# Long convolution with the products as the stationary operand and the Toeplitz rows moving

### What does this kernel compute?

```python
def _L1_xattn_ref(v, k, bias, x1, x2, num_heads):
    vr = v.reshape(B, H, num_heads, L)
    x1r = x1.reshape(B, H, num_heads, L)
    x2r = x2.reshape(B, H, num_heads, L)
    kv = vr[:, :, :, None, :] * x2r[:, :, None, :, :]
    k_f = jnp.fft.rfft(k.astype(jnp.float32), n=fft_size)
    y = jnp.fft.irfft(jnp.fft.rfft(kv, n=fft_size) * k_f[None, :, None, None, :], n=fft_size)[..., :L]
    skip = bias.astype(jnp.float32).reshape(H, num_heads)[None, :, :, None, None]
    y = y + kv * skip
    out = jnp.einsum('bhijl,bhil->bhjl', y, x1r)
    return out.reshape(B, D, L)
...
x = x + _L1_xattn_ref(_layernorm(x, axis=-1), L1_xattn_k, fside_S2_0, ctx_2048, ctx_2048, 8)
```

### What was edited?

The operands of the convolution matmul change places: the 128 products of one pair of batches are stationary, and the rows of the Toeplitz matrix (up to 512 times) move. So a result has (batch, i, j) on partitions and time along the row. The weighing reads x repeated eight times over the rows, which four DMAs per kernel bring from DRAM. The sum over i is a matmul with a 0/1 matrix `pick`. ScalarE copies the sum out, a DMA stores it to DRAM, and it is loaded tile by tile and added to the residual: eight tiles beside the later kernels, eight after the last. The skip term is worked out per tile, for 16 tiles next to the first 16 kernels, with a matmul that sums groups of eight channels. The flip matmuls go: normalization writes its result backwards, and `ctx_rows` holds only the backwards x. GpSimd makes the products as before, and ScalarE and VectorE order their work anew. The core of the diff follows, without the lines that are taken out, which the kernel above shows.

```diff
+        SLOTS, XSLOTS, BACKS, YBANKS = 4, 2, 4, 5
+        PAIRS, SPLIT = B // 2, TC - 1
+        x_spread = sb("x_spread", [P, XSLOTS, PAIRS, T])
+        prod = sb("prod", [P, 2, PAIRS, T])
+        summed = sb("summed", [P, 2, T])
+        y_ps = ctx.enter_context(nc.psum_tensor("c_y", [P, YBANKS, T], F32))
+        sum_ps = ctx.enter_context(nc.psum_tensor("c_sum", [P, 2, T], F32))
...
         @block.sync
...
+            def spread(h):
+                if h >= XSLOTS:
+                    sp.wait_ge(prod_done, PAIRS * (h - XSLOTS + 1))
+                for pair in range(PAIRS):
+                    src = bass.AP(ctx_heads.tensor, (B * h + 2 * pair) * NH * T, [[T, 2 * NH], [0, NH], [1, T]])
+                    sp.dma_start(x_spread[:, h % XSLOTS, pair, :], src).then_inc(spread_landed[h % XSLOTS], 16)
...
+            def store_rows(h):
+                sp.wait_ge(sum_taken, h + 1)
+                sp.dma_start(conv_rows[h, :, :], summed[:, h % 2, :]).then_inc(rows_stored[h // HALF_H][h % 2], 16)
+            def load_back(n):
+                if n % HALF_TILES == 0:
+                    for par in range(2):
+                        sp.wait_ge(rows_stored[n // HALF_TILES][par], 16 * HALF_H // 2)
+                if n >= BACKS:
+                    sp.wait_ge(back_added, n - BACKS + 1)
+                b, cc = divmod(order[n], CC)
+                src = bass.AP(conv_rows.tensor, (cc * HALF_H * P + 32 * (b // 2) + NH * (b % 2)) * T, [[P * T, HALF_H], [T, NH], [1, T]])
+                sp.dma_start(back[:, n % BACKS, :], src).then_inc(back_landed[n % BACKS], 16)
...
+            for h in range(H):
+                if h + XSLOTS < H:
+                    spread(h + XSLOTS)
+                if h + SLOTS < H:
+                    load_k(h + SLOTS)
+                    load_x(h + SLOTS)
+                if h:
+                    store_rows(h - 1)
+                if h + 2 < TILES:
+                    load_tile(h + 2)
+                if 0 <= h - BACK_AT < HALF_TILES:
+                    load_back(h - BACK_AT)
+            store_rows(H - 1)
+            for n in range(HALF_TILES, TILES):
+                load_back(n)
...
         @block.scalar
...
+            def take_sum(h):
+                act.wait_ge(sum_full, h + 1)
+                if h >= 2:
+                    act.wait_ge(rows_stored[(h - 2) // HALF_H][h % 2], 16 * ((h - 2) % HALF_H // 2 + 1))
+                act.activation(summed[:, h % 2, :], sum_ps[:, h % 2, :], ACT.Copy).then_inc(sum_taken, 1)
...
+            for h in range(H):
+                if h + 1 < H:
+                    high(h + 1, 0)
+                    high(h + 1, 1)
+                if h:
+                    take_sum(h - 1)
+                if h + 1 < TILES:
+                    normalize_again(h + 1)
+                if h + 1 < H:
+                    high(h + 1, 2)
+            take_sum(H - 1)
...
         @block.vector
...
+                backwards = ln.normed[:, n % 2, :].rearrange("p (tc l) -> p tc l", tc=TC)[:, :, ::-1]
+                t = order[n]
+                dve.tensor_scalar(backwards, residual[:, t, :].rearrange("p (tc l) -> p tc l", tc=TC), ln.meanvar[:, t, 0:1], ln.rstd[:, t:t + 1],
+                                  ALU.subtract, ALU.mult).then_inc(ln.norm_done, 1)
...
+            def low_last(h):
+                dve.wait_ge(hi_done, SPLIT * (h + 1))
+                dve.tensor_tensor(kv_lo[:, h % 2, SPLIT - 1, :], kv[:, h % 2, SPLIT - 1, :], kv_hi[:, h % 2, SPLIT - 1, :].bitcast(F32),
+                                  ALU.subtract).then_inc(lo_last, 1)
+            def weigh(h, pair):
+                unit = PAIRS * h + pair
+                if pair == 0:
+                    dve.wait_ge(spread_landed[h % XSLOTS], 64 * (h // XSLOTS + 1))
+                    if h >= 2:
+                        dve.wait_ge(sum_full, h - 1)
+                dve.wait_ge(y_full, unit + 1)
+                dve.tensor_tensor(prod[:, h % 2, pair, :], y_ps[:, unit % YBANKS, :], x_spread[:, h % XSLOTS, pair, :], ALU.mult).then_inc(prod_done, 1)
+            def weigh_again(n):
+                dve.wait_ge(again_done, n + 1)
+                dve.wait_ge(tile_landed[n % 2], 16 * (n // 2 + 1))
+                if n >= 2:
+                    dve.wait_ge(eights_full, n - 1)
+                dve.scalar_tensor_tensor(inner[:, n % 2, :], again[:, n % 2, :], skip[:, order[n] % CC:order[n] % CC + 1], ctx_tile[:, n % 2, :],
+                                         ALU.mult, ALU.mult).then_inc(inner_done, 1)
+            def weigh_skip(n):
+                dve.wait_ge(eights_full, n + 1)
+                if n:
+                    dve.wait_ge(skip_added, n)
+                dve.tensor_tensor(outer_skip[:, :], skip_ps[:, :], ctx_tile[:, n % 2, :], ALU.mult).then_inc(outer_done, 1)
+            def add_skip(n):
+                dve.wait_ge(outer_done, n + 1)
+                tile = residual[:, order[n], :]
+                dve.tensor_tensor(tile, outer_skip[:, :], tile, ALU.add).then_inc(skip_added, 1)
+            def add_back(n):
+                if n == 0:
+                    dve.wait_ge(skip_added, TILES)
+                dve.wait_ge(back_landed[n % BACKS], 16 * (n // BACKS + 1))
+                tile = residual[:, order[n], :]
+                dve.tensor_tensor(tile, back[:, n % BACKS, :], tile, ALU.add).then_inc(back_added, 1)
+            low_last(0)
+            for h in range(H):
+                weigh(h, 0)
+                if h < TILES:
+                    weigh_again(h)
+                weigh(h, 1)
+                weigh(h, 2)
+                if h + 1 < H:
+                    low_last(h + 1)
+                if h < TILES:
+                    weigh_skip(h)
+                weigh(h, 3)
+                if h < TILES:
+                    add_skip(h)
+                if 0 <= h - BACK_AT - 1 < HALF_TILES:
+                    add_back(h - BACK_AT - 1)
+            for n in range(HALF_TILES, TILES):
+                add_back(n)
...
         @block.tensor
...
+            def convolve(h, pair):
+                unit, slot = PAIRS * h + pair, h % SLOTS
+                y = y_ps[:, unit % YBANKS, :]
+                cols = slice(pair * P, (pair + 1) * P)
+                if pair == 0:
+                    pe.wait_ge(k_landed[slot], 32 * (h // SLOTS + 1))
+                if unit >= YBANKS:
+                    pe.wait_ge(prod_done, unit - YBANKS + 1)
+                for mc in range(SPLIT):
+                    if pair == 0:
+                        if mc < SPLIT - 1:
+                            pe.wait_ge(lo_done, (SPLIT - 1) * h + mc + 1)
+                        else:
+                            pe.wait_ge(lo_last, h + 1)
+                    for k, (part, products) in enumerate(((0, kv_hi), (1, kv_hi), (0, kv_lo))):
+                        pe.matmul(y[:, mc * P:T], products[:, h % 2, mc, cols], toeplitz[:, slot, part, 0:T - mc * P],
+                                  start=(mc == k == 0), stop=False)
+                if pair == 0:
+                    pe.wait_ge(kv_done, TC * (h + 1))
+                pe.matmul(y[:, SPLIT * P:T], kv[:, h % 2, SPLIT, cols], diagonal[:, slot, :], start=False, stop=True).then_inc(y_full, 1)
+            def sum_up(h):
+                pe.wait_ge(prod_done, PAIRS * (h + 1))
+                if h >= 2:
+                    pe.wait_ge(sum_taken, h - 1)
+                for pair in range(PAIRS):
+                    mm = pe.matmul(sum_ps[32 * pair:32 * (pair + 1), h % 2, :], pick[:, :], prod[:, h % 2, pair, :], start=True, stop=True)
+                mm.then_inc(sum_full, 1)
+            def sum_eights(n):
+                pe.wait_ge(inner_done, n + 1)
                 if n:
+                    pe.wait_ge(outer_done, n)
+                pe.matmul(skip_ps[:, :], eights[:, :], inner[:, n % 2, :], start=True, stop=True).then_inc(eights_full, 1)
+            for h in range(H):
+                convolve(h, 0)
+                convolve(h, 1)
+                if h == 1:
+                    pe.wait_ge(picks_done, 1)
+                if h:
+                    sum_up(h - 1)
+                if h == 0:
+                    pe.wait_ge(picks_done, 3)
+                convolve(h, 2)
+                if h < TILES:
+                    sum_eights(h)
+                convolve(h, 3)
+            sum_up(H - 1)
```

More of the change, by code:

```diff
@@ L1028, in _, with long_convolution @@
                 down(groups * NB - 1, MC - 1)
-def long_convolution(nc, residual, ctx_rows, k_padded, k_split, skip, stats=None):
+def long_convolution(nc, residual, ctx_rows, ctx_heads, ctx_in, k_padded, k_split, conv_rows, skip_cols, stats=None):
     with ExitStack() as ctx:
@@ L1051, in long_convolution @@
         width = k_padded.shape[1]
-        SLOTS = 4
-        SPLIT = TC - 1
+        SLOTS, XSLOTS, BACKS, YBANKS = 4, 2, 4, 5
+        PAIRS, SPLIT = B // 2, TC - 1
         v_t = sb("v_t", [P, TC, B * C])
-        v_back = sb("v_back", [P, TC, B * C])
-        x_rows = sb("x_rows", [P, SLOTS, 2, TC * B * NH])
```

(237 more changed lines are left out.)

39 lines of the change are left out of this document (removed).

### What does the profiler show before the change?

One profiled execution on the slowest core, in us unless ns is written; L12 is line 12 of the kernel. 1 busy time (PEld: TensorE's weight loads), 2 busy tenths in 40 slices (PEclk: granted clock), 3 DMA queues, 4 the chain that ended last, 5 costly groups with the idle time before them and its releaser, 6 DMA issues. The chain is left out here.

```text
span 2229.7 us, 27676 instructions
## 1 busy us (share of the span) xinstructions
PE 1922.6 (86%) x9393; PEld 1403.5 (63%) x9394; DVE 1275.3 (57%) x1784; ACT 757.0 (34%) x1302; POOL 466.6 (21%) x388
## 2 busy tenths in 40 slices
PE   2788888888599999999977777774599999999996
PEld 2333333333478888888855555553489998789875
DVE  4777787775423323233359999997444444444442
ACT  2366666668311212121142112112233333333331
POOL 3212122200000000000037667650202202220211
PEclk7799999999789999999989999997699999999998
DMA  6333333330110101000022324315224424442431
GB/s 186 65 68 63 63 63 66 60 61 2 57 57 0 57 0 56 0 0 0 0 68 68 81 81 87 76 35 208 78 98 127 115 71 128 128 135 77 128 92 19
DMA packets 65640, 157.54 MB, mean 71 GB/s; under 512 B 13961, under 2 KB 20329, under 8 KB 65545
## 3 DMA queue, kind: packets, MB, share of 16 engines
q1 hardware_dynamic: 55000, 135.05, 22.0%
q0 software_dynamic: 8960, 18.89, 4.5%
q10 hardware_dynamic: 1584, 2.36, 0.5%
HBM read 113.51 MB, written 19.14 MB: 59 GB/s over the span
## 5 line engine op out<-in xcount | busy, mean ns | idle before, releaser
L445 DVE TENSOR_REDUCE a_maxima<-a_ring 128x2 f32<-128x1024 f32 x256 | 300.4, 1219 | 22.6 <-PE a_ring L587 22.5
L360 ACT ACTIVATE a_weights<-a_score_ps 128x512 f32<-128x512 f32 x468 | 254.1, 595 | 162.2 <-PE a_score_ps L615 153.2
L1339 PE MATMUL c_y<-c_kv_hi,c_toeplitz 128*128 128x512 f32 x576 | 213.2, 454 | 72.0 <-DVE c_kv_lo L1226 71.2
L957 DVE TENSOR_TENSOR f_inter<-f_silu,f_gu_ps 128x512 f32<-128x512 f32 x64 | 44.0, 688 | 321.5 <-ACT f_silu L876 321.5
L1824 DVE TENSOR_TENSOR e_inter<-e_silu,e_unit 128x320 f32<-128x320 f32 (+1 forms) x88 | 50.9, 579 | 269.3 <-PE e_unit L1894 249.0
L1339 PEld LDWEIGHTS c_y<-c_kv_hi,c_toeplitz 128*128 128x128 f32 x576 | 117.5, 209 | 124.6 <-issue 88.6
L1745 POOL DMA_INDIRECT out<-e_y,r_add_rows x40 | 64.8, 1619 | 508.7 <-DVE e_y L1841 499.9
L1894 PE MATMUL e_unit<-e_x_hi,e_gu_hi 128*128 (+1 forms) x704 | 159.8, 349 | 11.9 <-issue 11.9
L876 ACT ACTIVATE f_silu<-f_gu_ps 128x512 f32<-128x512 f32 x64 | 38.3, 598 | 379.8 <-PE f_gu_ps L999 379.8
L1187 POOL TENSOR_TENSOR c_kv<-c_v_back,c_x_rows 128x512 f32<-128x512 f32 x128 | 146.8, 1158 | 86.6 <-PE c_y L1342 86.4
L1894 PE MATMUL e_unit<-e_x_hi,e_gu_lo 128*128 (+1 forms) x704 | 159.6, 349 | 0.0
(11 more groups left out here) (253 smaller groups left out, 3599.8 us busy)
## 6 DMA issues: line engine op xcount, KB each, us to landing
r_raw<-in_experts SPq DMA_DIRECT2D x64, 768.0 KB, 4.3
c_toeplitz<-k_split SPq DMA_DIRECT2D x32, 512.0 KB, 5.0
f_raw<-in_ffn SPq DMA_DIRECT2D x16, 768.0 KB, 6.8
c_x_rows<-in_ctx_rows SPq DMA_DIRECT2D x32, 256.0 KB, 2.6
a_ctx_raw<-in_ctx SPq DMA_DIRECT2D x8, 512.0 KB, 3.8
a_stack0q<-a_qk_hi SPq DMA_DIRECT2D x64, 64.0 KB, 2.3
a_stack1k<-a_qk_hi SPq DMA_DIRECT2D x64, 64.0 KB, 2.3
a_stack1q<-a_qk_hi SPq DMA_DIRECT2D x64, 64.0 KB, 2.3
```

What stands on the lines that cost most here:

```text
L360: act.activation(weights[:, step % 2, 2 * u + half, :], score_ps[:, (2 * pair + half) % BANKS, :], ACT.Exp, scale=SCALE).then_inc(exp_done, 1)
L445: dve.tensor_reduce(maxima[:, h // 8, :, h % 8 // 2, tc], unit_banks(("max", m, i)), AX.X, ALU.max).then_inc(taken, 1)
L957: dve.tensor_tensor(inter[:, par, :], silu[:, par, :], gu_ps[:, bank(g, t, m), 1, :], ALU.mult).then_inc(mult_done, 1)
L1339: mm = pe.matmul(y_ps[:, par, lc, :], toeplitz[:, slot, part, cols], products[:, par, mc, :], start=(mc == k == 0), stop=(mc == lc and k = ...
```

### What were the times without the change?

| | |
|---|---|
| time, median of 3 runs | 2230.91 us (2227.78 to 2231.67) |
| profiled execution | 2231.53 us |
| its span | 2229.7 us |
| TensorE busy | 1922.6 us (86%) |
| VectorE busy | 1275.3 us (57%) |
| ScalarE busy | 757.0 us (34%) |
| GpSimd busy | 466.6 us (21%) |
| granted TensorE clock, mean | 0.936 |

### What did the forecast say?

With TensorE and DMA as candidate bounds, it took 9.5 us a kernel: loop 30 us less, flip pass 10 less, tail 4 more, together -36 us, so 2195 us, range 2152 to 2228.

### What happened to the run time?

Change in run time: -2.6%.

The kernel got faster: 2171.64 us against 2229.57 us before (medians of four runs each), a ratio of 0.974 (95% interval 0.972 to 0.976), 58 us less where 36 were forecast. All of it lies in the convolution stage. The timeline gives the marks of this stage in both kernels: the reciprocal that opens the normalization, the first convolution matmul, the last VectorE work of the loop and the first statistics of the next block. The columns are start us, us, engine and line.

The account below looks back on a forecast made before the run.

Parts of the forecast that it names:

- VectorE no longer binds, about 6 us a kernel: Convolution loop: without reductions and per-kernel skip work, VectorE keeps about 6 us a kernel and stops setting the pace.
- TensorE 9.8 us a kernel, or 8.8 at a higher clock: Convolution loop: TensorE needs 8.1 + 1.1 + 0.6 = 9.8 us a kernel, perhaps 8.8 if the granted clock rises from 0.9.
- DMA 8.7 to 10 us a kernel, so 9.5 for the loop: Convolution loop: some 2.2 MB a kernel at 225 to 258 GB/s takes 8.7 to 10 us; 9.5 us was taken.
- The sum over i is cheap, 1.1 us, because four matmuls on 32 columns overlap: Convolution loop, TensorE: the four matmuls summing over i overlap, as attention's of that shape do, costing 1.1 us a kernel.
- The flip pass gives 10 us and the tail costs 4: Around the loop: dropping the flip pass ahead saves some 10 us; a DRAM round trip adds an estimated 4 to the tail.
- The strongest way to slower: Convolution loop: DMA queue delivers the repeated x late at every kernel, 11 us a kernel, about 2243 us; slower had chance 0.12.

Follow-up runs that it names:

- run 30: Not a label: "that run" is the kernel before with VectorE's reductions reading one of eight products, 2201.18 us; 30 counts skip-term multiplications.

### Why the prediction had the direction right and the loop 19 us too slow

The main cause: VectorE paced the loop before (busy 99 of 100 us), above all with its reductions over i, four of 1.13 us a kernel, and the change replaces these by matmuls on TensorE. The loop fell from 10.44 to 8.90 us a kernel, 49 of the 58 us. With only the reductions nearly emptied in the old kernel, the loop took 65.6 us less. So the matmuls and the rest that the change adds give back a part of what the missing reductions are worth. The change also takes the skip term for each kernel off VectorE, 2.6 us a kernel before (four operations of 0.85, 0.41, 0.45 and 0.88 us on average). No run took that work away alone, so how the 49 us divide between the two is not shown.

- *VectorE no longer binds, about 6 us a kernel.* Right. It is busy 67 of 100 us while the 16 tiles of the skip term run beside the loop and 48 after, which is some 6.2 us of a 9.26 us kernel and 4.0 of an 8.41 us one. It waits 81.7 us for TensorE's results.
- *TensorE 9.8 us a kernel, or 8.8 at a higher clock.* The second was nearly right, and the step that failed is that I did not settle for it and let DMA set the pace. A kernel takes 8.41 us: four pairs of batches at 1.81 us each (one starts at 1254.51, the next at 1256.32) make 7.24, and the sum over i brings it to 8.41. One with a skip tile takes 9.26 (1250.04 to 1259.30), 0.85 more for the matmul that sums groups of eight channels. The mean with the start is 8.90. The first figure carried over a TensorE time that was measured at a granted clock of 0.90; here TensorE was busy 100 of 100 us and the clock was 1.00, the level of 2.4 GHz, in the whole loop.

```profile
1250.04 0.73 PE L1352 MATMUL c_y<-c_toeplitz,c_kv_hi 128*128 128x512 f32 x2
...
1254.51 0.70 PE L1352 MATMUL c_y<-c_toeplitz,c_kv_hi 128*128 128x512 f32 x2
...
1256.32 0.70 PE L1352 MATMUL c_y<-c_toeplitz,c_kv_hi 128*128 128x512 f32 x2
...
1258.30 1.07 PE L1364 MATMUL c_sum<-c_prod,c_pick 128*32 128x512 f32 x8
1259.30 0.73 PE L1352 MATMUL c_y<-c_toeplitz,c_kv_hi 128*128 128x512 f32 x2
```

- *DMA 8.7 to 10 us a kernel, so 9.5 for the loop.* This is the term that was mis-sized: (9.5 - 8.90) x 32 = 19 us of the 23 us between 2195 and 2171.64. The queue moved 247 to 256 GB/s at a share of 0.90, which makes an estimated 274 to 284 GB/s for a full queue, where I had worked out 225 to 258 from stretches in which it was only about a third busy. At 274, some 2.2 MB a kernel takes 8.0 us, just under TensorE. That DMA was not the bound is shown by a run: with the repeated x loaded for two kernels only, the share fell to 0.54 and the stage kept its length (317.0 against 317.6 us).
- *The sum over i is cheap, 1.1 us, because four matmuls on 32 columns overlap.* Right, and it is what the change stands on. Four more such matmuls, each in a column group of its own, added 0.84 us a kernel, and four in the same column group added 3.39 us. The Trainium skill, TensorEngine Tiling (Array Packing), Key Properties, says that different tiles of the array can execute their matmuls in parallel. The two runs agree, with a factor of 4.0.
- *The flip pass gives 10 us and the tail costs 4.* Nearly right: the head of the stage, up to the first convolution matmul, is 12.5 us shorter and the tail, behind the last weighing, 3.7 longer. Neither part was undone by itself, so that the flip pass alone gives the 12.5 is read from the trace and not shown by a run.

The strongest way to slower, the repeated x arriving late at every kernel, did not happen: in the loop VectorE's weighing waits for TensorE.

### What carries over to other kernels?

A reduction that keeps VectorE busy can go to TensorE as a matmul with a 0/1 matrix. Here that paid although TensorE was already busy 78 of 100 us, since it was VectorE that TensorE waited for. With 32 output columns, put the pieces into different column groups: here that is 0.84 against 3.39 us a kernel. And when TensorE will be the next bound, price its work at the clock it gets when it runs without waits, and judge a DMA queue's limit from a stretch in which it is busy.

### What did the runs show of the hardware?

In the kernel before, the clock fell after a long wait of TensorE, as this stretch shows. After a wait of 1.06 us the pairs of 512-column matmuls kept 0.62 us, at a granted clock of 1.00 (1238 to 1245 us). After a wait of 3.40 us they soon took 1.05 us, at a granted clock of 0.55 (1249.7 to 1253.2 us), close to the lower of its two levels, 1.2 GHz. TensorE was busy all through that stretch, and then they took 0.62 us again, at 1.00:

```profile
1238.11 0.72 PE L1339 MATMUL c_y<-c_kv_hi,c_toeplitz 128*128 128x512 f32 x2 [1.06 <-DVE c_kv_lo L1226]
...
1238.89 0.62 PE L1339 MATMUL c_y<-c_kv_hi,c_toeplitz 128*128 128x512 f32 x2
...
1248.83 0.72 PE L1339 MATMUL c_y<-c_kv_hi,c_toeplitz 128*128 128x512 f32 x2 [3.40 <-DVE c_kv_lo L1226]
...
1249.74 1.05 PE L1339 MATMUL c_y<-c_kv_hi,c_toeplitz 128*128 128x512 f32 x2
...
1253.27 0.62 PE L1339 MATMUL c_y<-c_kv_hi,c_toeplitz 128*128 128x512 f32 x2
```

With the reductions of the kernel before nearly emptied, TensorE and its weight loads waited at most 1.6 us at a time for the split products, and the granted clock was 1.00 from 1180 to 1440 us.

The group of four sum matmuls costs more than a second one behind it: 8.41 - 7.24 = 1.17 us a kernel against 0.84. The Trainium skill, TensorEngine Tiling (Array Packing), Key Properties, says that a change of tiling mode drains the engine. The 0.33 us between the two prices fits that, since a second group on 32 columns behind the first adds no change of mode, but no run took the switch alone away.

VectorE's time for one and the same instruction differed with what GpSimd was doing when it began. With the reductions of the kernel before nearly emptied, the multiplication for the skip term went from a mean of 447 to 1317 ns:

```profile
L1263 DVE TENSOR_TENSOR c_skip_term<-c_x_rows,c_skip_sum 128x256 f32<-128x256 f32 x32 | 42.1, 1317 | 0.0
```

In that run 30 of the 31 from 1180 us on began beside a running GpSimd instruction and took 1.36 to 1.39 us. The last one began when GpSimd had no more work, and took 0.41 us, as nearly all of them did in the kernel before:

```profile
1244.07 1.29 POOL L1193 TENSOR_TENSOR c_kv_lo<-c_kv,c_kv_hi 128x512 fp32r<-128x512 f32 x1
1244.28 1.37 DVE L1263 TENSOR_TENSOR c_skip_term<-c_x_rows,c_skip_sum 128x256 f32<-128x256 f32 x1
...
1435.37 0.41 DVE L1263 TENSOR_TENSOR c_skip_term<-c_x_rows,c_skip_sum 128x256 f32<-128x256 f32 x1
```

In the changed kernel the split of the last block went the other way, from a mean of 1517 to 870 ns. The Trainium skill, SBUF — State Buffer, SBUF: two separate sides, says that VectorE, in an instruction with two SBUF inputs, and GpSimd, in one that reads SBUF, share a port pair, which the one that starts first holds for its whole instruction while the other is blocked. The durations agree with that; no run took GpSimd's work away to show it.
